# Self attention and the transform behind it as one loop over token tiles

### What is the reference?

```python
x = x + xattn(layernorm(x), ctx, ...)                  # cross attention
x = x + attn(layernorm(x), w_q, w_k, w_v, w_o)         # causal self attention, 16 heads of 32
x = x + ffn(layernorm(x), SU_ug, SU_dp, Wscale_ug, Wscale_dp, W_up, W_gate, W_down)

def bitlinear(x, w):
    sw = 1.0 / clip(mean(abs(w)), 1e-05)
    wq = clip(round(w * sw), -1.0, 1.0) / sw
    sx = 127.0 / clip(max(abs(x), axis=-1), 1e-05)
    xq = clip(round(x * sx), -128.0, 127.0) / sx
    return einsum('bse,oe->bso', xq, wq)

def attn(x, w_q, w_k, w_v, w_o):
    q, k, v = [bitlinear(x, w) for w in (w_q, w_k, w_v)]   # split into heads
    p = softmax(where(causal, q @ k.T / sqrt(32), -1e30))
    return bitlinear(p @ v, w_o)

def ffn(x, ...):                                       # fwht: Walsh-Hadamard transform
    x = fwht(x * SU_ug) / 64
    x = silu(x @ W_gate.T * scale_g) * (x @ W_up.T * scale_u)
    return (fwht(x * SU_dp) / 64) @ W_down.T * scale_d
```

### What was edited?

Self attention and the transform become one function, `build_post`. In turn i of its loop each engine works on several tiles at once: tile i+1 is projected and normalised, tile i gets its queries, keys, values and scores, tile i-1 its softmax and outputs, tile i-2 its output projection and second layernorm, and tiles i-3 and i-4 the transform, two tiles at a time in the Hadamard matmuls. Queries and keys are made for 128 tokens at a time instead of 512. The mask is written into PSUM by a bf16 matmul with the identity, and the scores are accumulated onto it; ScalarE copies them out, where VectorE added the mask before. The bias of the cross attention's values is folded into a row by one set of matmuls, and GpSimd adds that row to `x`. In the feed-forward the down projection of a hidden slice now follows the next slice's hidden matmuls, with four PSUM banks that hold the four token tiles of the half; the high and low parts of the hidden values have three slots instead of 16. Some semaphores of cross attention are merged.

```diff
-def build_self(nc, io, keep):
...
-def build_transform(nc, io, keep):
...
+def build_post(nc, io, keep):
...
+@block.gpsimd
...
+    bias(0)
+    for i in range(FIRST, END):
+        if tile(i - 1):
+            divide(i - 1)
+        if tile(i + 1):
+            root(0, i + 1)
+        if tile(i + 2):
+            bias(i + 2)
+        if tile(i):
+            shift(i)
+        if tile(i - 2):
+            root(1, i - 2)
+@block.scalar
...
+    def scores(t):
+        act.wait_ge(s_mm, t + 1)
+        act.wait_ge(abs_done, 4)
+        if t >= 2:
+            act.wait_ge(pt_mm, 2 * (t - 1))
+        nc.scalar.copy(S[:, t % 2].rearrange("p i r b n -> p i (r b n)"), low_half()).then_inc(scopy_done, 1)
+
+    for i in range(FIRST, END):
+        if tile(i):
+            turned1(i)
+        if tile(i - 3):
+            high_z(i - 3)
+        if tile(i - 2):
+            turned2(i - 2)
+        if tile(i):
+            values(i)
+        if tile(i - 1):
+            turned_p(i - 1)
+        if tile(i):
+            scores(i)
+        if tile(i + 1):
+            scale1(i + 1)
+        if i == FIRST:
+            total(2)
+            total(3)
+            scale_w(2)
+            nc.scalar.copy(hadr[:], had[:]).then_inc(small_done, 1)
+        if tile(i - 1):
+            outputs(i - 1)
+        if tile(i):
+            exp(i)
+        if i == 0:
+            scale_w(3)
+        if tile(i - 1):
+            scale2(i - 1)
+        if tile(i - 2):
+            normal2(i - 2)
+        if tile(i - 3) and i % 2 == 0:
+            high_y((i - 3) // 2)
+@block.vector
...
+    def factor(n, t, src, done):
+        me.step(dve.tensor_reduce(amax[:, n, t:t + 1], src, AX_X, ALU.max, apply_absolute_value=True))
+        me.settle()
+        me.step(dve.tensor_scalar(amax[:, n, t:t + 1], amax[:, n, t:t + 1], 1e-5, None, ALU.max))
+        me.settle()
+        me.step(dve.reciprocal(inv[:, n, t:t + 1], amax[:, n, t:t + 1]))
+        me.settle()
+        dve.tensor_scalar(xscale[:, n, t:t + 1], inv[:, n, t:t + 1], 127.0, None, ALU.mult).then_inc(done, 1)
+
...
+    def queries_keys(t):
+        row = a_row[:, t % 2, :].unsqueeze(1).broadcast_to([P, C, P])
+        dve.wait_ge(q_mm, t + 1)
+        dve.wait_ge(arow_done, t + 1)
+        if t >= 2:
+            dve.wait_ge(s_mm, t - 1)
+        dve.scalar_tensor_tensor(out=qT[:, t % 2], in0=q_ps[:, :].rearrange("p (c n) -> p c n", c=C), scalar=qk_scale[:, 0:1],
+                                 in1=row, op0=ALU.mult, op1=ALU.mult).then_inc(qk_done, 1)
+        dve.wait_ge(k_mm, t + 1)
+        dve.tensor_tensor(kT[:, t % 2], k_ps[:, :].rearrange("p (c n) -> p c n", c=C), row, ALU.mult).then_inc(qk_done, 1)
+
+    def maxima(t):
+        dve.wait_ge(scopy_done, t + 1)
+        if t >= 2:
+            dve.wait_ge(shift_done, t - 1)
+        dve.tensor_reduce(smax[:, t % 2, :], flat(t), AX_X, ALU.max).then_inc(smax_done, 1)
+
...
+    for i in range(FIRST, END):
+        if tile(i):
+            quantise1(i)
+            share(0, 2, i, dq1_done)
+        if tile(i - 1):
+            sums(i - 1)
+        if tile(i - 4) and i % 2:
+            low_y((i - 4) // 2)
+        if tile(i - 3):
+            low_z(i - 3)
+        if tile(i + 1):
+            first_sum(i + 1)
+        if i == FIRST:
+            means(0)
+            me.step(dve.scalar_tensor_tensor(out=qk_scale[:], in0=wmean[:, 0:1], scalar=SM_SCALE / (127.0 * 127.0), in1=wmean[:, 1:2],
+                                             op0=ALU.mult, op1=ALU.mult))
+        if tile(i):
+            queries_keys(i)
+        if tile(i + 1):
+            normal(i + 1)
+            factor(0, i + 1, xn[:, (i + 1) % 2, :], xscale1_done)
+        if i == FIRST:
+            ternary(0)
+            ternary(1)
+            means(1)
+            ternary(2)
+        if tile(i - 2):
+            second_sum(i - 2)
+        if tile(i):
+            maxima(i)
+        if tile(i - 2):
+            centre(i - 2)
+        if i == 0:
+            ternary(3)
+        if tile(i - 1):
+            dve.wait_ge(o_done, 2 * i)
+            factor(1, i - 1, o[:, (i - 1) % 2, :], xscale2_done)
+            share(1, 3, i - 1, dq2_done)
+            quantise2(i - 1)
+@block.tensor
...
+        for w, ps, done in ((0, q_ps, q_mm), (1, k_ps, k_mm)):
+            if t == 0:
+                pe.wait_ge(wb_done, w + 1)
+            if w:
+                pe.wait_ge(x1_done, min(t + 2, NT))
+            for oc in range(C):
+                for c in range(C):
+                    last = pe.matmul(ps[:, oc * P:(oc + 1) * P], wb[:, w, c, oc * P:(oc + 1) * P], xqT[:, 0, t % 2, c, :],
+                                     start=c == 0, stop=c == C - 1)
+            last.then_inc(done, 1)
+        if t == 0:
+            pe.wait_ge(wb_done, 3)
+            pe.wait_ge(su_done, 1)
...
+        for i in range(4):
+            pe.matmul(s_ps[:, i, 0:4 * L], identb[:], maskb[:].rearrange("p g n -> p (g n)"), start=True, stop=False,
+                      skip_group_check=True)
+        for r in range(2):
+            for bb in range(2):
+                toks = slice(bb * L, (bb + 1) * L)
+                for jj in range(2):
+                    for i in range(4):
+                        rows = slice(HD * i, HD * i + HD)
+                        last = pe.matmul(s_ps[L * jj:L * jj + L, i, (2 * r + bb) * L:(2 * r + bb + 1) * L],
+                                         qT[rows, t % 2, 2 * r + jj, toks], kT[rows, t % 2, 2 * r + jj, toks],
+                                         start=False, stop=True, skip_group_check=True)
...
+    for i in range(0, END):
+        if tile(i):
+            turn1(i)
+        if tile(i - 2):
+            turn2(i - 2)
+        if tile(i - 3):
+            turn_z(i - 3)
+        if tile(i):
+            queries_keys_values(i)
+        if tile(i - 2):
+            result(i - 2)
+        if tile(i - 1):
+            turn_p(i - 1)
+        if tile(i):
+            scores(i)
+        if tile(i - 1):
+            outputs(i - 1)
+        if tile(i - 3) and i % 2 == 0:
+            mix((i - 3) // 2)
+        if tile(i + 2):
+            project(i + 2)
...
 def build_ffn(nc, io, keep, out):
...
+    for n in range(2 * NF):
+        if n + 1 < 2 * NF:
+            high_w(n + 1)
+        if n >= 1:
+            high(n - 1)
+        if n < NF:
+            high_down(n)
+        gate(n)
...
+    def result(half):
+        for t in range(4):
+            dve.wait_ge(y_mm, 4 * half + t + 1)
+            dve.tensor_tensor(x[:, 4 * half + t, :], y_ps[t][:, :], x[:, 4 * half + t, :], ALU.add).then_inc(y_done, 1)
+
+    for n in range(2 * NF):
+        if n < NF:
+            low_down(n)
+        product(n)
+        low(n)
+        if n == NF:
+            result(0)
+    result(1)
...
+    def down(n):
+        f, s = n % NF, n % HS
+        pe.wait_ge(hlo_done, n + 1)
+        pe.wait_ge(wdlo_done, f + 1)
+        for t in range(4):
+            if n == NF:
+                pe.wait_ge(y_done, t + 1)
+            tok = slice(t * P, (t + 1) * P)
+            pe.matmul(y_ps[t][:, :], h_hi[:, s, tok], wd_hi[:, f, :], start=f == 0, stop=False)
+            pe.matmul(y_ps[t][:, :], h_hi[:, s, tok], wd_lo[:, f, :], start=False, stop=False)
+            last = pe.matmul(y_ps[t][:, :], h_lo[:, s, tok], wd_hi[:, f, :], start=False, stop=f == NF - 1)
+            if f == NF - 1:
+                last.then_inc(y_mm, 1)
+        if f < NF - 1:
+            last.then_inc(d_mm, 1)
+
+    for n in range(2 * NF):
+        hidden(n)
+        if n >= 1:
+            down(n - 1)
+    down(2 * NF - 1)
```

More of the change, by code:

```diff
@@ L75, in tile_keys @@
     return m, at + t * m
[L78 to L96, removed]
 SLICE = D // (B // 2)
@@ new lines, in build_post @@
+        amax = sb("c_amax", [P, 2, NT])
+        inv = sb("c_inv", [P, 2, NT])
+        xscale = sb("c_xscale", [P, 2, NT])
+        dq = sb("c_dq", [P, 2, NT])
+        xn = sb("c_xn", [P, 2, D])
+        o = sb("c_o", [P, 2, D])
+        xc = sb("c_xc", [P, 2, D])
+        xq = sb("c_xq", [P, 2, 2, D], BF16)
+        xqT = sb("c_xqT", [P, 2, 2, C, P], BF16)
+        a_row = sb("c_a_row", [P, 2, P])
+        qT = sb("c_qT", [P, 2, C, P])
+        kT = sb("c_kT", [P, 2, C, P])
+        V = sb("c_V", [P, 2, D])
@@ L1193, in build_self @@
[L1193 to L1204, removed]
+        v_ps, t_ps, k_ps, q_ps = [ctx.enter_context(nc.psum_tensor(f"c_{n}_ps", [P, 512], F32)) for n in "vtkq"]
@@ new lines, in build_post @@
+        y_ps, m_ps, bias_ps, row_ps = v_ps, k_ps, q_ps, v_ps
+        o_ps = [q_ps, k_ps]
+        wo_in, const_in = sem("c_wo_in"), sem("c_const_in")
+        pair_in = [sem(f"c_pair_in{n}") for n in range(NT // 2)]
+        w_in = [sem(f"c_w_in{n}") for n in range(4)]
+        CONSTS = (("o_b_row", ob_row), ("ident", ident), ("su_ug_cols", su), ("mask", mask), ("had", had))
+        N_CONST, N_PAIR = 16 * len(CONSTS), 48
+        dve_self, zeroed, small_done = sem("c_dve_self"), sem("c_zeroed"), sem("c_small_done")
```

(159 more changed lines are left out.)

706 lines of the change are left out of this document (297 added, 409 removed).

### What does the profiler show before the change?

How to read it: one execution, slowest core, us unless ns; L and a number is a source line. 1 busy time by engine, 2 the same in 40 slices (tenths; PEclk the granted TensorE clock), 3 DMA queues, 4 the chain that set the end, 5 groups by cost and what they waited for, 6 DMA issues and landing times. The chain is left out here.

```text
span 2270.0 us, 51006 instructions
## 1 busy us (share of the span) xinstructions
PE 2169.3 (96%) x21341; PEld 1792.8 (79%) x21344; DVE 863.3 (38%) x2303; ACT 947.4 (42%) x1716; POOL 783.7 (35%) x603
## 2 busy tenths in 40 slices
PE   7999999999999999999999999999999667689999
PEld 6788888888888888888888888888887436467887
DVE  4343333333333343343333333333334476534121
ACT  3344453536262635352626253544445324344140
POOL 4433443344233433442434243333431005033140
PEclk9999999999999999999999999999999875799999
DMA  4111112011110111112111111111110400033120
GB/s 158 39 38 56 36 41 66 30 43 49 48 54 20 49 48 54 34 36 61 40 35 54 43 49 34 45 56 36 41 34 13 177 1 2 23 107 126 48 91 19
DMA packets 70997, 115.39 MB, mean 51 GB/s; under 512 B 47184, under 2 KB 48848, under 8 KB 68464
## 3 DMA queue, kind: packets, MB, share of 16 engines
q1 hardware_dynamic: 67216, 105.79, 14.7%
q10 hardware_dynamic: 3552, 6.34, 0.8%
HBM read 103.69 MB, written 8.42 MB: 49 GB/s over the span
## 5 line engine op out<-in xcount | busy, mean ns | idle before, releaser
L458 ACT ACTIVATE b_kT<-b_kv,b_kb 128x366 f32<-128x366 f32 (+2 forms) x320 | 169.9, 531 | 656.4 <-PE b_kv L820 648.8
L818 PE MATMUL b_kv<-b_hi,w_hi 128*128 128x366 f32 (+2 forms) x1280 | 428.7, 335 | 14.7 <-DVE w_lo L676 14.7
L819 PE MATMUL b_kv<-b_lo,w_hi 128*128 128x366 f32 (+2 forms) x1280 | 399.6, 312 | 0.0
L820 PE MATMUL b_kv<-b_hi,w_lo 128*128 128x366 f32 (+2 forms) x1280 | 397.8, 311 | 0.0
L598 DVE COPY b_V<-b_kv 122x512 f32<-122x512 f32 (+2 forms) x208 | 143.9, 692 | 588.8 <-PE b_kv L842 413.4
L840 PE MATMUL b_kv<-w_hi,b_hi 128*122 128x512 f32 (+2 forms) x832 | 353.6, 425 | 0.0
L642 DVE CUSTOM_DVE_ANT_0 b_S<-b_s,b_rb 128x366 f32<-128x366 f32 (+2 forms) x640 | 276.3, 488 | 194.1 <-PE b_s L951 192.5
L842 PE MATMUL b_kv<-w_hi,b_lo 128*122 128x512 f32 (+2 forms) x832 | 329.1, 396 | 0.0
L841 PE MATMUL b_kv<-w_lo,b_hi 128*122 128x512 f32 (+2 forms) x832 | 328.9, 395 | 0.0
L818 PEld LDWEIGHTS b_kv<-b_hi,w_hi 128*128 128x128 f32 x1280 | 242.2, 189 | 62.9 <-issue 56.1
L488 ACT ACTIVATE b_S<-b_S,b_nm,b_rq 128x1344 f32<-128x1344 f32 (+1 forms) x256 | 268.0, 1052 | 1.1
(11 more groups left out here) (199 smaller groups left out, 3049.8 us busy)
## 6 DMA issues: line engine op xcount, KB each, us to landing
b_raw<-in_ctx_txt SPq DMA_DIRECT2D x48, 732.0 KB, 4.2
f_wraw<-in_w_up_gate SPq DMA_DIRECT2D x32, 512.0 KB, 3.6
b_raw<-in_ctx_img SPq DMA_DIRECT2D x16, 516.0 KB, 3.6
b_raw<-in_ctx_txt SPq DMA_DIRECT2D x16, 512.0 KB, 3.8
b_spare<-in_q_w SPq DMA_DIRECT2D x7, 1024.0 KB, 5.9
b_spare<-in_w_down SPq DMA_DIRECT2D x8, 512.0 KB, 5.3
wd_spill<-b_spare SPq DMA_DIRECT2D x8, 512.0 KB, 5.9
f_wdraw<-wd_spill ACTq DMA_DIRECT2D x16, 256.0 KB, 3.4
```

Of the source, the lines that this page charges most:

```text
L458: nc.scalar.activation(kT[:, oc, 0:n], k_ps[:, 0:n], ACT.Identity, bias=bias).then_inc(k_done, 1)
L818: pe.matmul(out, w_hi[:, w, c, o], h[:, c, :], start=c == 0, stop=False)
L819: pe.matmul(out, w_hi[:, w, c, o], l[:, c, :], start=False, stop=False)
L820: last = pe.matmul(out, w_lo[:, w, c, o], h[:, c, :], start=False, stop=c == C - 1)
```

### How long did it take before?

| what | value |
|---|---|
| median of 3 runs | 2272.03 us |
| profiled execution: its time, its span | 2271.76 us, 2270.0 us |
| mean granted clock of TensorE, as a share of full speed | 0.972 |
| busy share of TensorE, VectorE, ScalarE, GpSimd | 96%, 38%, 42%, 35% |
| first transfer of self attention issued at | 1777.58 us |
| last high part of the transform on ScalarE begins at | 1989.38 us |
| first matmul of the feed-forward begins at | 1994.50 us |

### What was predicted before the run?

The prediction took 212 us of self attention and transform as bound by a chain of phases over eight tiles, not one engine. 2272 - 7.5 (pipelined stage) - 2.5 (feed-forward) = 2262 us, range 2236 to 2294 us.

### What happened to the run time?

Change in run time: +0.35%.

The kernel got slower by a third of a per cent: 2278.73 us, the median of 12 runs, against 2271.74 us for 12 runs of the kernel before; the ratio is 1.0035, with a 95% interval of 1.0023 to 1.0048. The profiled execution took 2278.94 us, with a span of 2277.1 us.

The account below looks back on a forecast made before the run.

Parts of the forecast that it names:

- The argument on the feed-forward: Feed-forward: of 9.8 us weight waits, all but 5.2 can hide behind the down projection; some 4 us gained, 1.5 lost.
- The pipelined stage: Self attention and transform: 40 + 15 + 7 x 17.5 + 27 = 204.5 us, 7.5 us less than before.
- the fill: Start of the pipelined stage: loading, two projections and three ternary weights take some 40 us first, as before.
- the turns: Pipeline loop: tile 0 takes 15 us, then seven turns of 17.5 us each, hand-offs included.
- the drain: End of the pipelined stage, after the turns: put at 27 us.
- VectorE does about 12 us of a turn's work [...] before the maxima are complete: Pipeline turn, VectorE: about 12 us of work, two reductions of 1.22 us among it, before GpSimd subtracts the maxima.
- the part behind the maxima: Rest of a turn: GpSimd's subtraction 1.90 us, ScalarE's exponentials 1.06 and scaling 0.71, then VectorE's quantisation.
- a second loop of 17 us: TensorE's work per turn at full clock: projection, queries, keys, scores, outputs and transform, estimated at 17 us.
- eight times 0.63 us: TensorE's projection in a turn: eight passes a tile, 0.63 us each at the mixed clock of before.
- TensorE's clock: Rival in the pipeline: clock near 0.75, turn 21 us, stage 229 us, kernel 2286 us; chance of slower 0.38.

Follow-up runs that it names:

- the kernels with a swap in the loop alone: The change with ScalarE's scaling ahead of its exponentials (1.0010), VectorE's next-tile sum ahead of the low part (1.0009), or both (0.9990 of the kernel before).

### Why was the prediction wrong?

The prediction was 2262 us, faster by 10 us; measured were 2278.73 us, slower by 7. The argument on the feed-forward was right. The pipelined stage was put at 204.5 us and took 227.0 us: 1.1 us more in the fill, 11.8 us in the turns, which were put at 15 us for the first tile and 17.5 us for each of the seven others, and 9.6 us in the drain.

**The main cause.** The pipeline did not remove the waits between phases; it replaced them by a chain of hand-offs through four engines of fixed order (TensorE, VectorE, ScalarE, GpSimd), which ran eight times at 18.7 us while TensorE was busy 72% and VectorE 62% of the time, with 78 us of fill and drain around it that overlap little. That makes 227.0 us in the trace after where the phases took 213.4 us in the trace before, and the 5.3 us won in the feed-forward do not pay for it. The chain is shown in the middle of the loop, in the four turns of tiles 3 to 6, which took 77.2 us: in each TensorE waited 1.1 us, ahead of its key matmuls, for VectorE's sum of the next tile. With that sum put earlier in VectorE's order, which neither adds nor removes an instruction, the wait was gone, and the four turns took 73.0 us at the same granted clock, 0.98; the kernel went from 1.0035 (1.0023 to 1.0048) to 1.0009 (0.9997 to 1.0020) of the kernel before. The rival, that VectorE's work fills the turn, fell: with 10 us more of it, the mask addition put back on VectorE, the kernel took 1.0020 (1.0007 to 1.0033) of the kernel before, no more than the change. With three orders changed (that sum, ScalarE's scaling ahead of its exponentials, and the sums of the weights earlier in the fill) the stage took 213.7 us, only as much as the phases, and the kernel 0.9981 (0.9971 to 0.9992) of the kernel before, not better, as far as these runs can tell, than with the feed-forward of the change alone, 0.9986 (0.9977 to 0.9996).

**The turn** was forecast at 17.5 us and measured at 18.7 us on average: 17.5 us in the first three, 19.3 us in the four of tiles 3 to 6, 19.5 us in the last. The step that failed is "VectorE does about 12 us of a turn's work [...] before the maxima are complete" (the largest scores of each row, which the softmax subtracts): it added up VectorE's operations and left out what they wait for. In one of the four turns, from 1888.52 to 1908.21 us of the trace after, 15.2 us went by from VectorE's first quantisation, that of the normalised tile, to the end of the maxima, 4.3 us of them in two waits: 2.67 us for the high part of the transform's input, with the next tile's sum, whose operand was complete, standing in the queue behind it; and 1.67 us for ScalarE's copy of the scores. The work itself, 10.8 us, was less than forecast, and the part behind the maxima took 4.5 us, where 5.5 were left for it. TensorE was put beside that as a second loop of 17 us, without waits. The estimate of its work was too high: it was busy 14.7 us in each of the four turns, at a clock of 0.98 (the projection's 64 matmuls of before were busy 30.5 us, 3.8 us a tile, and not eight times 0.63 us). What it lacked were the waits, 4.3 us in each of the four turns.

Not every wait lies on the chain. With ScalarE's scaling put ahead of the exponentials, alone, VectorE's wait for it in the turn of the same tile fell from 1.59 to 0.67 us, but the wait for the high part grew from 2.67 to 3.67 us, and the four turns took 77.9 us. That kernel still took only 1.0010 (0.9998 to 1.0022) of the kernel before; its trace has the gain in the fill, the first three turns and the last, and how much of it is owed to the swap was not separated.

**The drain** was forecast at 27 us and took 36.6 us. TensorE's timeline after, from the first Hadamard matmul behind the last tile's outputs (start, duration, idle time ahead in brackets), and then the drain in four stretches (length, busy us of PE, PEld, DVE, ACT, POOL, the clock, DMA share, GB/s):

```profile
1977.74 0.58 PE L1695 MATMUL c_s<-c_z_hi,c_hadr 128*128 128x256 f32 x1
...
1983.30 0.40 PE L1584 MATMUL c_t_ps<-c_identb,c_xq 128*128 128x128 bf16 x4
...
1985.91 0.63 PE L1681 MATMUL c_s<-c_ident,c_xc 128*128 128x128 f32 x4 [2.21 <-DVE y_lo L1501]
...
1992.81 1.12 PE L1681 MATMUL c_s<-c_ident,c_xc 128*128 128x128 f32 x4 [3.80 <-ACT c_xc L1327]
```

```profile
1967.00:1977.00 10.00, 7.87 (x74) 6.05 (x74) 4.74 (x9) 2.63 (x5) 2.89 (x2) 0.50 0.01 2
1977.00:1985.00 8.00, 6.70 (x52) 6.41 (x50) 2.17 (x7) 3.50 (x5) 0.00 (x0) 0.72 0.00 1
1985.00:1995.00 10.00, 3.06 (x12) 1.45 (x12) 4.31 (x8) 2.38 (x4) 0.99 (x1) 0.67 0.00 0
1995.00:2003.00 8.00, 5.47 (x32) 5.27 (x32) 1.39 (x2) 1.01 (x1) 0.00 (x0) 0.78 0.00 0
```

The last tile's quantised output was ready at 1981.56, but its transposition started at 1983.30, because the Hadamard matmuls of an earlier pair, begun at 1977.74, stand ahead of it in TensorE's queue. Behind that, TensorE's steps wait for results of VectorE and ScalarE, 2.2 and 3.8 us in the lines shown. TensorE stood idle 5.0 us just ahead of the drain, and its clock was 0.50 in the first stretch, the lower of its two levels, 1.2 GHz; over the drain it was 0.66. Where the trace has the same work at both levels, the low one took nearly twice as long: eight transpositions took 1.91 us and the four matmuls of the output projection 1.89 us in the drain's first stretch, 1.04 and 1.02 us for the tile before. From such pairs, with the outputs (3.6 against 2.1 us) and the Hadamard matmuls (0.21 against 0.12 us apart), an estimate of what the clock cost the drain is up to 7 us. What of the 9.6 us each of the two, the order and the clock, costs was not separated by a run.

**The fill** was forecast at 40 us; it took 41.1 us, and 39 us in the kernels with a swap in the loop alone.

**TensorE's clock** was the rival by which the kernel would be slower: 0.75 in the pipeline, turns of 21 us and a stage of 229 us. The stage came near that, 227.0 us, by another way: the granted clock was 0.91 over the eight turns and 0.98 in the four of tiles 3 to 6, where the attention loop of before had 0.50, and these four turns were longer than forecast all the same. At the ends the clock was lower, 0.71 in the fill and 0.66 in the drain.

**The feed-forward** was forecast to give 2.5 us; the traces show 5.3 us, and put alone into the kernel before it brought 0.9986 (0.9977 to 0.9996), 3.2 us. The mechanism was right: the waits for weights fell from 9.8 us to the first one, 6.1 us.

The Trainium skill, "Perfetto Trace Analysis", section "Optimization Strategy", says that where the most-contended engine changes over time, interleaving the regimes may improve performance. By that rule this change could have paid; the measurement says that it did not, 227.0 against 213.4 us. The same section of the Trainium skill says that the same gap repeating on the engine that should be saturated can mean too little on-chip memory (SBUF or PSUM) for the next tile. TensorE, the fullest engine, has such a gap, 1.1 us in each of the four turns of tiles 3 to 6, but it went by VectorE's order alone, without another buffer.

### What carries over to other kernels?

A loop that pipelines tiles over engines is as long as its chain of hand-offs, not as the sum of an engine's operations: write each engine's order down for one turn, and ask at every operation what it waits for and what stands behind it that could run already. Closing a gap is not yet a shorter loop: VectorE's wait for the scaling closed and its next wait grew by as much, while the 1.1 us on TensorE, the fullest engine, came out of the turn. With eight tiles the fill and the drain are a third of the stage (78 of 227 us), so a pipeline has to win more per turn than it seems. When a busy share falls short on every engine, swap the order at a gap that repeats on the fullest one before moving work between engines, and measure the turn, not the gap.

### What did the runs show of the hardware?

VectorE's subtraction that makes the low part of the hidden values took 2,365 ns on average in the feed-forward of the change and 718 ns before, for the same shape, and VectorE's busy time there rose from 73 to 118 us. In the change it falls together with GpSimd's subtraction on the weights, and ends 0.55 us behind it; the last one, with GpSimd idle, took 0.69 us. From the timeline after:

```profile
2186.99 2.39 POOL L1811 TENSOR_TENSOR f_wlo<-f_wraw,f_whi 128x1024 fp32r<-128x1024 f32 x1 [5.86 <-ACT f_whi L1821]
...
2187.46 2.47 DVE L1870 TENSOR_TENSOR f_h_lo<-f_h,f_h_hi 128x512 fp32r<-128x512 f32 x1 [0.90 <-ACT f_h_hi L1833]
...
2269.85 0.69 DVE L1870 TENSOR_TENSOR f_h_lo<-f_h,f_h_hi 128x512 fp32r<-128x512 f32 x1 [0.69 <-ACT f_h_hi L1833]
```

It cost nothing, because TensorE had no wait there. The Trainium skill, "SBUF — State Buffer", section "SBUF: two separate sides", says that VectorE and GpSimd share a pair of ports as an exclusive lock, which a VectorE operation with two SBUF inputs takes against a GpSimd operation that reads SBUF, and that the one that comes second is held up for the whole instruction of the first. The trace agrees: the operation started 0.47 us behind GpSimd's and took the 1.92 us that were left of that and 0.55 us more.

In the pipeline GpSimd was the second of the two: its subtraction of the maxima took 1.90 us in the first two turns and 2.34 us in the six others, in which VectorE's centring of an older tile had begun 0.16 us ahead of it (1903.62 and 1903.78 us in the turn shown). The forecast of the turn had 1.90 us for it.
